# Last chunk's second product token-major on gated weights; column-tiled routers, routing weights by block transposes, Pool's second norm, moved routing

## The diff under test

The router's product is computed with the weights (padded to 32 columns) stationary, and the four token tiles write four 32-partition strips of one bank; VectorE turns it by a block transpose. The routing weights are likewise turned on VectorE (`wst_t`), stored to DRAM from there in three kinds (whole, high, low), spread from the whole ones first, and the split ones that the bias product reads are then loaded back. The TensorE transposes, the ScalarE copy and the VectorE copy that did this go away. The second norm and the low split of batches 2 and 3 move from VectorE to Pool, the late norms, routers and routing steps to other chunks, the bias product from chunk 3 to 12 of a batch, and the routing's tables from PSUM to SBUF. The last chunk's second product has the activations stationary and a second-layer weight already multiplied by the last batch's gate (built once, early) as moving operand, in f32, so that it gives token-major rows; VectorE adds them to x while the sum of the other 17 chunks is scaled and transposed, and then adds that. Declarations of semaphores are left out.

```diff
-    WHOLE = 96
+    G = 32
+    WHOLE, HI, LO = range(3)
-    H2_LATE = ((B - 2, 0), (B - 1, 26))
-    LOGITS_LATE = ((B - 2, 14), (B - 1, 31))
+    H2_LATE = ((B - 2, 0), (B - 1, 8))
+    LOGITS_LATE = ((B - 2, 5), (B - 1, 13))
-    ROUTE_ATTENTION = (6, 6, 6)
-    ROUTE_PASSAGE = (2, 4)
+    ROUTE_ATTENTION = (6, 6, 7)
+    ROUTE_PASSAGE = 10
-    NORM2_LAST = 20
-    H2_LO_LATE = ((B - 2, 19), (B - 1, 35))
-    ROUTE_AT = (0, 3, 2)
-    WT_AT = (12, 12, 11)
+    ROUTE_FROM = {2: 1, 20: 2, 34: 3}
+    BIAS_AT = 12
...
-        router_w = late_sb[:, o:o + E]; o += E
+        router_w = late_sb[:, o:o + G]; o += G
...
+        ones = sb("ones", [P, P])
+        gate_diag = sb("gate_diag", [P, D])
+        w2_gated = sb("w2_gated", [P, D])
...
-        wst = sb("wst", [P, T, WHOLE + E])
-        flat_wst = wst[:].rearrange("p t n -> p (t n)")
+        lgt = sb("lgt", [P, T, G])
+        wst = sb("wst", [P, 3, T, G])
+        flat_wst = wst[:].rearrange("p k t g -> p (k t g)")
+        wst_t = sb("wst_t", [P, 3, P])
-        wt_rows = sb("wt_rows", [WHOLE + E, 2, S])
-        wt_dram = nc.dram_tensor("wt_dram", [B, E, S], F32).ap()
+        wt_dram = nc.dram_tensor("wt_dram", [B, 3, G, S], F32).ap()
...
-        y_last_ps = (a_ps, q_ps)
-        def in_q_bank(n, width, count):
-            o = (B + n) * T * E
-            t = q_ps[:, o:o + count * width]
+        y_last_ps = (a_ps, bank[0])
+        last_ps = (q_ps, acc_ps[0])
+        def table(n, width, count):
+            t = late_sb[:, n * T * E:n * T * E + count * width]
...
+        logits_ps = q_ps[:, 0:T * G].rearrange("p (t g) -> p t g", t=T)
+        pr = table(0, E, T)
...
+            def load_split(b):
+                sp.wait_ge(wt_t_zeroed, 1)
+                sp.wait_ge(wt_split_stored, 32 * (b + 1))
+                if b >= 2:
+                    sp.wait_ge(accumulated, (b - 1) * NK)
+                for q, kind in ((0, HI), (32, LO), (64, HI)):
+                    sp.dma_start(full(wt_t[q:q + E, b % 2]), wt_dram[b, kind, 0:E]).then_inc(wt_t_in[b % 2], 16)
             def spread_weights(b):
-                sp.wait_ge(wt_rows_ready, b + 1)
-                sp.dma_start(wt_dram[b], wt_rows[WHOLE:WHOLE + E, b % 2]).then_inc(wt_stored, 16)
+                sp.wait_ge(wst_turned, b + 1)
+                sp.dma_start(wt_dram[b, WHOLE].rearrange("g (t n) -> t g n", t=T), wst_t[:, WHOLE]).then_inc(wt_stored, 16)
+                for kind in (HI, LO):
+                    sp.dma_start(wt_dram[b, kind].rearrange("g (t n) -> t g n", t=T), wst_t[:, kind]).then_inc(wt_split_stored, 16)
...
-                    sp.dma_start(wb[b % 2][:, e - 1], wt_dram[b, e - 1:e].to_broadcast([P, S])).then_inc(wb_in[e], 16)
+                    sp.dma_start(wb[b % 2][:, e - 1], wt_dram[b, WHOLE, e - 1:e].to_broadcast([P, S])).then_inc(wb_in[e], 16)
+                load_split(b)
...
+            pool.memset(full(wt_t[:]), 0.0).then_inc(wt_t_zeroed, 1)
+            pool.memset(ones[:], 1.0).then_inc(ones_ready, 1)
...
-            rsqrt_var(1, 2, var_eps2_ready, rstd2_ready)
-            rsqrt_var(1, B - 1, var_eps2_ready, rstd2_ready)
-            for b in range(2, B):
-                router_exp(b)
+            norm2(2)
+            h2_split_lo(2)
+            norm2(B - 1)
+            router_exp(2)
+            h2_split_lo(B - 1)
+            router_exp(B - 1)
...
-            def weight_rows(b):
...
-                if u == U - 1:
-                    weight_rows(0)
...
             def y_evac(b, cs=slice(0, S)):
-                act.wait_ge(accumulated, (b + 1) * NK)
+                act.wait_ge(accumulated, min((b + 1) * NK, B * NK - 1))
...
-                split_hi(K)
-                if b + 1 < B and k == WT_AT[b] + 2:
-                    weight_rows(b + 1)
+                if K < B * NK - 1:
+                    split_hi(K)
...
-            def norm2(b, t):
...
-            def h2_split_lo(b):
...
             def router_logits(b):
-                dve.tensor_tensor(lg[:, b], q_ps[:, b * T * E:(b + 1) * T * E].rearrange("p (t e) -> p t e", t=T),
-                                  rb_sb[:, None, :].to_broadcast([P, T, E]), ALU.add).then_inc(logits_ready, 1)
+                dve.transpose(lgt[:].rearrange("p t g -> p (t g)"), q_ps[:, 0:T * G]).then_inc(logits_turned, 1)
+                dve.wait_ge(logits_turned, b + 1)
+                dve.tensor_tensor(lg[:, b], lgt[:, :, 0:E], rb_sb[:, None, :].to_broadcast([P, T, E]), ALU.add).then_inc(logits_ready, 1)
...
-                    dve.wait_ge(wst_transposed, b)
-                step(dve.tensor_copy, wst[:, :, 0:E].bitcast(F32R), wt)
+                    dve.wait_ge(wst_turned, b)
+                step(dve.tensor_copy, wst[:, HI, :, 0:E].bitcast(F32R), wt)
-                dve.tensor_copy(wst[:, :, 64:64 + E].bitcast(F32R), wt)
-                step(dve.tensor_copy, wst[:, :, WHOLE:WHOLE + E], wt)
+                step(dve.tensor_copy, wst[:, WHOLE, :, 0:E], wt)
-                dve.tensor_tensor(wst[:, :, 32:32 + E].bitcast(F32R), wt, wst[:, :, 0:E], ALU.subtract).then_inc(wst_ready, 1)
+                dve.tensor_tensor(wst[:, LO, :, 0:E].bitcast(F32R), wt, wst[:, HI, :, 0:E], ALU.subtract).then_inc(wst_ready, 1)
-            def weights_t(b):
...
+                dve.wait_ge(route_steps_done, count[0])
+                dve.wait_ge(wst_ready, b + 1)
+                if b:
+                    dve.wait_ge(wt_stored, 16 * b)
+                    dve.wait_ge(wt_split_stored, 32 * b)
+                dve.transpose(wst_t[:].rearrange("p k n -> p (k n)"), wst[:].rearrange("p k t g -> p (k t g)")).then_inc(wst_turned, 1)
+                yield
...
+                    dve.tensor_scalar(gate_diag[:], ident[:], gb[:, B - 1:B], None, ALU.mult).then_inc(gate_diag_ready, 1)
+                if u == 2:
+                    dve.wait_ge(gate_row_mm, 1)
+                    dve.wait_ge(w2_in, 16)
+                    dve.tensor_tensor(w2_gated[:], w2_sb[:, 0, (HC - 1) * D:], o_ps[:, 0:D], ALU.mult).then_inc(w2_gated_ready, 1)
...
-                        route_on(ROUTE_ATTENTION[2])
+                        route_on(ROUTE_ATTENTION[1])
...
-                    route_on(ROUTE_PASSAGE[0])
-                    for t in range(T):
-                        norm2(2, t)
-                    route_on(ROUTE_PASSAGE[1])
+                    route_on(ROUTE_PASSAGE)
...
-                if u == U - 2:
-                    route_on(ROUTE_ATTENTION[1])
+                if u == U - 1:
+                    route_on(ROUTE_ATTENTION[2])
...
-            weights_t(0)
...
+                dve.wait_ge(last_plus_x1_ready, h + 1)
+                dve.tensor_tensor(out_sb[:, (B - 1) % 2, ts], y_last_ps[h][:, 0:HT * P].rearrange("p (t d) -> p t d", t=HT),
+                                  out_sb[:, (B - 1) % 2, ts], ALU.add).then_inc(out_ready, 1)
+            def last_half(h):
+                ts = slice(h * HT, (h + 1) * HT)
+                dve.wait_ge(last_mm, h + 1)
-                dve.tensor_tensor(out_sb[:, (B - 1) % 2, ts], y_last_ps[h][:, 0:HT * P].rearrange("p (t d) -> p t d", t=HT),
-                                  x1_sb[:, B - 1, ts], ALU.add).then_inc(out_ready, 1)
+                dve.tensor_tensor(out_sb[:, (B - 1) % 2, ts], last_ps[h][:, 0:HT * P].rearrange("p (t d) -> p t d", t=HT),
+                                  x1_sb[:, B - 1, ts], ALU.add).then_inc(last_plus_x1_ready, 1)
...
-                if b + 1 < B:
-                    if b and k == ROUTE_AT[b]:
-                        route = router_steps(b + 1)
-                    if b == 0 or k >= ROUTE_AT[b]:
-                        next(route, None)
-                if K > 1:
+                if ROUTE_FROM.get(K, 1) > 1:
+                    route = router_steps(ROUTE_FROM[K])
+                if K >= min(ROUTE_FROM):
+                    next(route, None)
+                if 1 < K < B * NK - 1:
-                    if K == when + 1:
+                    if K == when + 2:
-                if b + 1 < B:
-                    if b and k >= ROUTE_AT[b]:
-                        next(route, None)
-                    if k == WT_AT[b] + 3:
-                        weights_t(b + 1)
-                if NORM2_LAST <= K < NORM2_LAST + T:
-                    norm2(B - 1, K - NORM2_LAST)
-                for late, when in H2_LO_LATE:
-                    if K == when:
-                        h2_split_lo(late)
+                if K >= min(ROUTE_FROM):
+                    next(route, None)
+            for h in range(HB):
+                last_half(h)
...
+                else:
+                    pe.wait_ge(w2_gated_ready, 1)
...
-                if b >= 2:
-                    pe.wait_ge(wt_t_ready, b - 1)
-                if b == B - 1:
-                    pe.wait_ge(out_ready, 1)
...
-                    pe.wait_ge(wst_ready, b)
+                    pe.wait_ge(logits_turned, b)
```

(78 more changed lines are left out.)

## The program it belongs to

```python
mod = (silu(c) @ wmod).reshape(4, 6, 1, 128)
sa, ca, ga, sb, cb, gb = (mod[:, i] for i in range(6))   # ga, gb: |.| at least 0.25
h = layernorm(x) * (1 + ca) + sa
x = x + ga * attention(h, Wq, Wk, Wv)                     # one head, softmax
h = layernorm(x) * (1 + cb) + sb
p = softmax(h @ router_w + router_b)                      # 8 experts
weights = p where p is among the token's top 2, else 0
y = gelu(h @ sw1 + sb1) @ sw2 + sb2                       # shared expert, 128 -> 256 -> 128
y += sum_e weights[:, e] * (gelu(h @ rw1[e] + rb1[e]) @ rw2[e] + rb2[e])
return x + gb * y
```

## Baseline

| what | value |
|---|---|
| time, median of 3 runs | 170.21 us (170.01 to 170.56) |
| the profiled execution: its time, its span | 168.91 us, 167.1 us |
| PE, DVE, ACT, POOL busy over the span | 160.8, 141.6, 132.6, 48.2 us |
| stretch 72 to 88 us: PE, DVE, ACT, POOL busy | 16.00, 13.64, 12.99, 6.95 us |
| stretch 88 to 104 us | 15.94, 15.34, 13.01, 0.00 us |
| stretch 104 to 120 us | 16.00, 15.25, 14.17, 5.89 us |
| stretch 160 to 167.1 us | 3.72, 2.14, 1.90, 0.00 us |
| all waits of PE named by the profile | 1.0 + 1.0 + 0.4 + 0.3 us before 17 us, 0.7 us at the end |
| granted TensorE clock | 1.00 in every stretch |

### One profiled run, no edit

How to read it: one execution, slowest core, us unless ns; L and a number is a source line. 1 busy time by engine, 2 the same in 40 slices (tenths; PEclk the granted TensorE clock), 3 DMA queues, 4 the chain that set the end, 5 groups by cost and what they waited for, 6 DMA issues and landing times.

```text
span 167.1 us, 3025 instructions
## 1 busy us (share of the span) xinstructions
PE 160.8 (96%) x834; PEld 129.9 (78%) x834; DVE 141.6 (85%) x394; ACT 132.6 (79%) x247; POOL 48.2 (29%) x59
## 2 busy tenths in 40 slices
PE   7699999999999999999999999999999999999992
PEld 5466778989999878888888787888888888888860
DVE  2888957977997999997799989899999898989842
ACT  3347977898799799988597789889888889888842
POOL 3347066839996030000690000291000000000000
PEclk9999999999999999999999999999999999999999
DMA  4991000000000970000680100085010086010001
GB/s 110 374 426 57 4 0 0 2 4 0 0 0 11 248 255 0 0 0 10 212 287 4 56 6 0 31 268 211 2 65 0 20 273 217 0 65 4 0 0 63
DMA packets 7184, 13.72 MB, mean 82 GB/s; under 512 B 1096, under 2 KB 2016, under 8 KB 6912
## 3 DMA queue, kind: packets, MB, share of 16 engines
q1 hardware_dynamic: 7024, 13.53, 24.2%
q10 hardware_dynamic: 144, 0.00, 0.0%
HBM read 12.42 MB, written 1.11 MB: 81 GB/s over the span
## 4 chain that ended last, share of the span: by engine, by line
PE 90%; DVE 3%; DMA 2%; POOL 2%; ACT 1%; issue 1%; SPq 0%; ACTq 0%
PE bank L970 22%; PE bank L972 22%; PE bank L971 22%; PE bank L1064 9%; PE bank L1038 4%; PE bank L1026 3%; DMA early_sb<-early 2%; PE bank L1091 2%; PE bank L1050 2%; PE bank L1102 1%; PE bank L1080 1%; PE bank L1205 1%; DVE nmax L670 1%; DVE n_sb L644 1%; PE bank L1003 1%
## 5 line engine op out<-in xcount | busy, mean ns | idle before, releaser
L577 ACT ACTIVATE p_sb<-bank,late_sb 128x512 f32<-128x512 f32 x72 | 49.3, 685 | 6.3 <-PE bank L972 5.3
L589 ACT ACTIVATE t_hi<-pt_sb 128x512 fp32r<-128x512 f32 x64 | 40.3, 630 | 6.8 <-DVE pt_sb L906 6.1
L914 DVE TENSOR_TENSOR t_lo<-pt_sb,t_hi 128x512 fp32r<-128x512 f32 x64 | 43.8, 684 | 1.5 <-ACT t_hi L589 1.3
L970 PE MATMUL bank<-t_hi,w_hi 128*128 128x512 f32 x72 | 29.4, 408 | 0.2
L970 PE MATMUL bank<-h_hi,w_hi 128*128 128x512 f32 x72 | 28.9, 402 | 0.0
L972 PE MATMUL bank<-h_hi,w_lo 128*128 128x512 f32 x72 | 28.5, 396 | 0.0
L971 PE MATMUL bank<-t_lo,w_hi 128*128 128x512 f32 x72 | 28.5, 396 | 0.0
L971 PE MATMUL bank<-h_lo,w_hi 128*128 128x512 f32 x72 | 28.5, 396 | 0.0
L972 PE MATMUL bank<-t_hi,w_lo 128*128 128x512 f32 x72 | 28.5, 395 | 0.0
L408 POOL TENSOR_TENSOR ex<-euler,le 128x32 f32<-128x32 f32 x2 | 12.8, 6418 | 39.6 <-DVE le L716 39.6
L906 DVE TENSOR_TENSOR pt_sb<-p_sb,wb_even 128x512 f32<-128x512 f32 x32 | 21.9, 684 | 1.7 <-ACT p_sb L577 1.7
(11 more groups left out here) (132 smaller groups left out, 243.6 us busy)
## 6 DMA issues: line engine op xcount, KB each, us to landing
wb_even<-wt_dram SPq DMA_DIRECT2D x16, 256.0 KB, 5.0
w_sb<-wt_dram SPq DMA_DIRECT2D x16, 256.0 KB, 5.1
w_sb<-w SPq DMA_DIRECT2D x2, 1152.0 KB, 8.2
x_sb<-x SPq DMA_DIRECT2D x3, 256.0 KB, 4.3
out<-x_sb SPq DMA_DIRECT2D x3, 256.0 KB, 2.0
early_sb<-early SPq DMA_DIRECT2D x2, 192.0 KB, 3.8
x_sb<-x SPq DMA_DIRECT2D x2, 128.0 KB, 2.3
out<-x_sb SPq DMA_DIRECT2D x2, 128.0 KB, 1.7
```

Source lines behind the costliest of these rows:

```text
L577: act.activation(act_sb[:, K % SL], hid_ps[K % AHEAD][:], ACT.Gelu, bias=b1[:, k // HC, k % HC:k % HC + 1]).then_inc(gelu_ready, 1)
L589: act.activation(t_hi[:, K % SL], src[:, K % SL], ACT.Copy).then_inc(t_hi_ready, 1)
L914: dve.tensor_tensor(t_lo[:, K % SL], src[:, K % SL], full(t_hi[:, K % SL]), ALU.subtract).then_inc(t_lo_ready, 1)
L970: pe.matmul(ps, lhs[0], rhs[0], start=start, stop=False)
```

## Expected

TensorE was taken to bound the kernel from about 24 us to the last product. Terms of 1.9 + 0.9 - 0.2 + 0.35 gave about 2.9 us, 2.6 after 0.3 for waits: 167.6 us, range 166.2 to 169.3 us.

## Timing with the edit

The kernel now needs 2.8% more time.

The changed kernel takes 174.88 us (median of 4 runs, 174.25 to 175.45), the kernel before beside it 170.11 us. The ratio is 1.0283, with a 95% interval of 1.0233 to 1.0332: slower, by 4.8 us. The profiled execution has a span of 173.0 us against 167.1.

What follows compares the result with a forecast made beforehand.

Steps and rivals of the forecast that it cites:

- What leaves TensorE's queue should leave the time, unless DVE ... now makes it wait: From about 24 us to the last product: work removed from TensorE shortens the kernel unless DVE or routing's DRAM trip delays it.
- DVE ... should end lighter: VectorE loses the 512-wide weight copies, two norms and two splits, gains block transposes, and should have less work; no size given.
- Weight transposes, 1.9 us: Four rounds of weight transposes leave TensorE, at 0.49 us of the chain each, about 1.9 us saved.
- Routers, 0.9 us counted: Four routers at 0.79 us each: about 2.2 us saved if column strips run side by side, nothing if not; 0.9 counted.
- Tail, 0.35 us: At the kernel's end: scaling can start about 0.7 us earlier, and the last add comes 0.3 to 0.4 us earlier.
- The way to a slower time that was named: Batch 0's weights finish later in attention, chunk 2 waits for them; a 3 us stall would give about 171 us.
- - 0.2: One small f32 product for the gate row is added, costing about 0.2 us.

## Review

### Why the prediction was wrong

The forecast was 167.6 us (166.2 to 169.3), 2.6 us faster; the changed kernel took 174.88 us against 170.11, 4.8 us slower.

**The main cause, by the runs, is that the routing's tables went from PSUM to SBUF.** With the tables alone put back in PSUM (which also needs later routers for two batches, behind the place where the time is lost), the kernel took 169.60 us, 5.3 us less. With the tables alone moved to SBUF in the old kernel, that took 171.47 us against 169.94 beside it, and TensorE waited 1.7 us at a place where it had not waited. The mechanism shows in the timelines: a routing step of VectorE on two SBUF operands takes 0.19 us with Pool idle, and up to 1.07 us when it starts in the middle of a subtraction or norm of Pool (GpSimd) on SBUF tiles of 256 or 512 columns, and it ends when Pool's operation ends; with an operand in PSUM it stays at 0.2 us. Seven such steps from 44 to 54 us took 4.9 us in all, where 0.19 us each would be 1.3. The Trainium skill, page "SBUF — State Buffer", section "Who interferes with whom", states it as a rule: a VectorE instruction with two SBUF inputs contends with a GpSimd instruction that reads SBUF, and reductions never do. The trace agrees: the reductions among the steps stay at 0.19 us.

**Step by step.**

- "What leaves TensorE's queue should leave the time, unless DVE ... now makes it wait": the condition was named and then passed over. After the change PE waits 5.2 us for the low parts of four chunks, a wait that the profile of before does not have. The busiest stretch was taken to be 88 to 104 us (PE 15.94 of 16 us, DVE 15.34); but from 56 to 72 us, where attention ends, DVE had been busy 15.93 us and PE 15.87. The delay fell where VectorE had no slack.
- "DVE ... should end lighter": this is the step that failed. Counting the operations gave fewer of them, and with each form of operation at its median duration DVE's work would indeed have been lighter, by about 2 us (an estimate from the two traces); but their durations were taken as fixed, and those that took longer than their median add about 8 us, where they had added under 1. DVE's busy time rose from 141.6 to 149.2 us. The move of the tables stood in the description of the change and was given no term at all, and the norms' move to Pool was counted only as relief.
- The norms on Pool: with them alone put back on VectorE the kernel took 172.08 us, 2.8 us less than the changed one. They are a second cost, and the trace shows it to be of the same kind. Batch 3's low split on Pool at 83.31 us holds a 512-column subtraction on VectorE for 1.79 us where 0.68 is usual. The two costs do not add: with the tables back in PSUM the norms' place is worth 0.3 us (169.60 against 169.29), and VectorE is busy 144.1 and 144.5 us: what it no longer loses beside Pool it spends on the norms. In the changed kernel, routing that is late makes the statistics late, so Pool's norm of batch 2 starts at 56.78 us, not 52.38 as with the tables in PSUM, and then meets the routing of batch 1; that this is the reason for the interaction is read from the traces and was not tried by itself.
- Weight transposes, 1.9 us: they are gone from TensorE. Routers, 0.9 us counted, 2.2 us if the column strips ran side by side and each router fell to a quarter (four times 0.79 us would then lose 2.4): each fell from 0.79 to 0.35 us, to somewhat under a half, 1.8 us in four, twice the term. The strips do run side by side: the eight weight loads of the router at 73.74 us all start within 0.05 us in the trace, though each takes 0.11 us, where those of a router before start 0.11 us apart. The Trainium skill, page "TensorEngine Tiling (Array Packing)", section "Key Properties", says that tiles can load weights and multiply in parallel; eight records in 0.35 us, 0.044 us each against 0.10 before, agree.
- Tail, 0.35 us: ScalarE's scaling starts 0.98 us after chunk 70's second product instead of 1.66 us, 0.7 us earlier, as forecast. The stretch from that product to the end of the last add fell from 3.63 to 2.96 us, 0.67 us, nearly twice the term.
- The way to a slower time that was named, chunk 2 waiting for weights that come late through DRAM, with about 171 us: the spread did start 4.3 us later, but no wait of VectorE for a DMA is named; VectorE itself was the late one.

**Where the expected gain is.** The terms come to 1.9 + 1.8 - 0.2 + 0.67 = 4.2 us, the first and third as forecast and the others as measured, yet even with tables and norms both put back the kernel took 169.29 us against 169.96, a ratio of 0.9988 (0.9940 to 1.0037). There PE still waits 2.5 us where attention ends: 0.9 us for the routing before the router of batch 1, 1.6 us for low parts, behind a VectorE (DVE) that does ten routing steps of batch 1 (eight of them after the norm) and 0.9 us of block transposes in front of the first chunk. Putting the routing of batch 0 in its old order moved one of these waits to another line and gave 169.81 us, the same within the spread. Taking the 2.5 us off leaves about 1.7 us of the terms. The medians show 0.7 us, and the interval of the ratio reaches to 1.0 us, so 0.7 us or more of the terms is not accounted for. That a shorter passage would bring the 2.5 us is likely by the trace, but was not tried.

### What to carry to other kernels

When a change moves small VectorE operands from PSUM to SBUF, or work to Pool, look at which operations now have two SBUF inputs and whether Pool runs beside them: the duration from the old trace no longer holds, and a chain of 0.2 us steps can pay the rest of a Pool operation at each. A saving on the engine that sets the pace is only as good as the slack of the next one at that place, here VectorE with 15.93 of 16 us busy from 56 to 72 us before the change. Two delays of one kind need a run with both undone, since their prices need not add.

### What the runs showed of the hardware

Pool's power operation on 128x32 elements, 5.89 us long, does not hold VectorE: 512-column operations on two SBUF inputs take 0.68 to 0.74 us beside it, while the 1.53 us subtraction on Pool right behind it stretches one to 1.79 us. So the length of Pool's operation does not decide it alone. Whether its kind does, or its number of columns (32 against 256 and 512), no run here separates.

A scaling on VectorE of one SBUF tensor (the gate's diagonal, 128x128, times a column) took 1.15 us beside Pool's 1.04 us norm, so not only operations on two tensors were caught. It stands in six of the kernels. In four it started 22 to 25 ns before Pool's operation and took 1.15 us; in two it started 28 and 29 ns before, took 0.28 us, and Pool's operation took 1.15 us instead of 1.04. So either engine can be the one that is held up, and a few nanoseconds went with which it was.
